# A top-64 softmax whose masking moves from VectorE to ScalarE and GpSimd

### What does this kernel compute?

```python
h = edge_filter(x)                              # 256 tokens x 256 features per image
h = h + attn(layernorm(h))
h = h + ffn(layernorm(h))

def attn(x):                                    # 16 heads of 64, 4 memory keys
    q, k, v = project(x); k, v = with_memory(k, v)
    q, k = l2norm(q), l2norm(k)
    dots = einsum('bhid,bhjd->bhij', q, k) * 10.0
    dots = einsum('hg,bgij->bhij', W_pre_th, dots)
    dots = where(causal, mask_value, dots)      # future keys
    top = top_k(dots, 64)[0]
    vk = top[..., -1:]
    dots = where(dots < vk, mask_value, dots)   # all under the 64th largest
    attn = softmax(dots, axis=-1)
    attn = einsum('hg,bgij->bhij', W_post_th, attn)
    out = einsum('bhij,bhjd->bhid', attn, v) * head_scale
    return (out * sigmoid(x @ Wg + bg)) @ Wo
```

### Which lines change?

VectorE no longer multiplies the exponentials by a comparison. Instead it gives a bias from the cut (one small TENSOR_SCALAR for a pair); ScalarE takes Relu(+-2^70 * (score - cut)), which is zero for kept scores and huge for others; GpSimd subtracts it from the scores (adds it to negated ones); ScalarE takes the exponential of the result and sums it in the same instruction. Negated scores are made by ScalarE as it copies them, not by VectorE. The product of the mixing matrix and the inverse sums moves from ScalarE to GpSimd. The exponentials come one slot later and the post products two slots behind the pair, after the score products; a pair's inverse stands in the third or sixth round of a later search of VectorE, by that search's length. The tile for the input image becomes a part of the tile `wide`.

```diff
 WARM_UP = 10
 TAKEN = -3e38
+LOWEST = -3e38
+STEEP = 2.0 ** 70
...
-    0: (("prev", "values", 0, 3), ("cur", "softmax"), ("prev", "values", 3, 4), ("prev", "gate_heads", 0, 3),
-        ("prev", "move_h"), ("prev", "gate_heads", 3, 4), ("next", "load_x"), ("cur", "v", 0, 1), ("next", "gray")),
-    1: (("cur", "v", 1, 4), ("cur", "softmax"), ("cur", "keep_h")),
-    2: (("cur", "softmax"), ("cur", "v", 4, 5), ("next", "edges", 0, 1)),
+    0: (("cur", "softmax"), ("next", "load_x"), ("next", "gray")),
+    1: (("prev", "values", 0, 3), ("cur", "softmax"), ("prev", "values", 3, 4), ("prev", "gate_heads", 0, 3),
+        ("prev", "move_h"), ("prev", "gate_heads", 3, 4), ("cur", "v", 0, 2)),
+    2: (("cur", "softmax"), ("cur", "keep_h"), ("cur", "v", 2, 5), ("next", "edges", 0, 1)),
...
+    def before(s, n, order):
+        return ((s - n) % NP, order if s >= n else ORDER)
...
+    def rounds(p):
+        return max(plan(2 * p + k)[1] for k in range(2))
+    def inverted_in(s, order):
+        return s if s + 1 == NP or rounds(order[s + 1]) >= 7 else s + 1
+    def inverted_early(s, order, first):
+        if s == 0:
+            return [] if first or inverted_in(NP - 1, ORDER) == NP - 1 else [NP - 1]
+        return [s - 1] if inverted_in(s - 1, order) == s else []
+    def inverted_late(s, order, last):
+        return [s] if inverted_in(s, order) == s else []
+    def negated(p):
+        return any(plan(2 * p + k)[0] == "low" for k in range(2))
...
-        x_in = sb("x_in", [P, C, TT, D])
...
+        under = sb("under", [P, 2, J])
+        spare = sb("spare", [P, 3, N])
...
+        x_in = wide[:, 2:2 + C * TT, :].rearrange("p (c t) d -> p c t d", c=C)
         squares = {"q": wide, "k": heads_t}
-        k_spread = x_in[:, 0, :, 0:P]
-        sum_rows = {"q": x_in[:, 1, 0], "k": x_in[:, 1, 1]}
+        k_spread = spare[:, 0].rearrange("p (t n) -> p t n", t=TT)
...
                 for k in range(2):
                     n = cols(2 * order[s] + k)
                     own = scores[:, s % 4, k, n - R:n]
-                    pool.tensor_tensor(own, own, future[:], ALU.add).then_inc(scores_ready, 1)
+                    pool.tensor_tensor(own, own, future[:], ALU.subtract if negated(order[s]) else ALU.add).then_inc(scores_ready, 1)
+            def drop(s, order):
+                for k in range(2):
+                    kind = plan(2 * order[s] + k)[0]
+                    if kind == "all":
+                        continue
+                    n = cols(2 * order[s] + k)
+                    kept = under[:, k, 0:n]
+                    pool.wait_ge(under_ready, tally(under_ready))
+                    pool.tensor_tensor(kept, scores[:, s % 4, k, 0:n], kept, ALU.add if kind == "low" else ALU.subtract
+                                       ).then_inc(kept_ready, 1)
+            def normalise_mix(s):
+                pool.wait_ge(inv_ready, tally(inv_ready))
+                for k in range(2):
+                    pool.tensor_scalar(mix_n[:, s % 2, k, :], post_mix[:], inv_total[:, s % 4, k:k + 1], 1.0, ALU.mult, ALU.mult
+                                       ).then_inc(mix_ready, 1)
...
                 if s + AHEAD < NP or not last:
                     mask_future(*later(s, AHEAD, order))
+                drop(s, order)
                 if s + AHEAD + 1 < NP or not last:
                     scale_rows(*later(s, AHEAD + 1, order))
+                for n in inverted_early(s, order, first) + inverted_late(s, order, last):
+                    normalise_mix(n)
...
-                if not (s == 0 and first):
-                    post_products(*before(s, order))
                 if s + AHEAD < NP or not last:
                     score_products(*later(s, AHEAD, order))
+                if s >= 2 or not first:
+                    post_products(*before(s, 2, order))
...
-            run(pe, tally.settle, prologue, background, core, lambda: post_products(NP - 1, LAST_ORDER))
+            run(pe, tally.settle, prologue, background, core, lambda: [post_products(s, LAST_ORDER) for s in (NP - 2, NP - 1)])
...
-                act.wait_ge(scores_free, tally(scores_free))
                 r = s % 2
+                sign = -1.0 if negated(order[s]) else 1.0
                 act.wait_ge(score_full[r], tally(score_full[r]))
                 for at, ks, n in score_parts(order[s]):
-                    ins = act.copy(scores[:, s % 4, ks[0]:ks[-1] + 1, 0:n],
-                                   score_ps[r][:, at:at + len(ks) * n].rearrange("p (k n) -> p k n", n=n))
+                    ins = act.mul(scores[:, s % 4, ks[0]:ks[-1] + 1, 0:n],
+                                  score_ps[r][:, at:at + len(ks) * n].rearrange("p (k n) -> p k n", n=n), sign)
...
-                act.wait_ge(max_ready, tally(max_ready))
-                for k in range(2):
-                    b = 2 * order[s] + k
-                    n = cols(b)
-                    kind = plan(b)[0]
-                    act.activation(probs[:, s % 2, k, 0:n], scores[:, s % 4, k, 0:n], ACT.Exp,
-                                   bias=neg_max[:, s % 2, k:k + 1], scale=-1.0 if kind == "low" else 1.0,
-                                   accum_out=total[:, s % 2, k:k + 1] if kind == "all" else None).then_inc(exp_ready, 1)
-            def normalise_mix(s, order):
-                act.wait_ge(inv_ready, tally(inv_ready))
-                for k in range(2):
-                    act.mul(mix_n[:, s % 2, k, :], post_mix[:], inv_total[:, s % 2, k:k + 1]).then_inc(mix_ready, 1)
+                p = order[s]
+                kinds = [plan(2 * p + k)[0] for k in range(2)]
+                sign = -1.0 if negated(p) else 1.0
+                views = [(scores[:, s % 4, k, 0:cols(2 * p + k)], under[:, k, 0:cols(2 * p + k)]) for k in range(2)]
+                whole = kinds.count("all")
+                if whole:
+                    act.wait_ge(all_ready, tally(all_ready, whole))
+                if whole < 2:
+                    act.wait_ge(cut_ready, tally(cut_ready))
+                for k, (src, dst) in enumerate(views):
+                    if kinds[k] != "all":
+                        act.activation(dst, src, ACT.Relu, bias=cut_bias[:, s % 4, k:k + 1],
+                                       scale=STEEP if kinds[k] == "low" else -STEEP).then_inc(under_ready, 1)
+                for k, (src, kept) in enumerate(views):
+                    if kinds[k] != "all":
+                        act.wait_ge(kept_ready, tally(kept_ready))
+                    act.activation(probs[:, s % 2, k, 0:cols(2 * p + k)], src if kinds[k] == "all" else kept, ACT.Exp, bias=neg_max[:, s % 4, k:k + 1], scale=sign,
+                                   accum_out=total[:, s % 4, k:k + 1]).then_inc(exp_ready, 1)
...
-                    exponentials(0, order)
                     return
-                if not (s == 0 and first):
-                    copy_probs(*before(s, order))
                 if s + AHEAD < NP or not last:
                     copy_scores(*later(s, AHEAD, order))
-                at["slot"], at["order"], at["more"] = s, order, s + 1 < NP or not last
+                if s >= 2 or not first:
+                    copy_probs(*before(s, 2, order))
+                at["slot"], at["order"], at["first"] = s, order, first
...
+                        act.wait_ge(wide_free, tally(wide_free))
                     act.dma_start(x_in[:], x[i + 1].rearrange("c (t p) d -> p c t d", p=P)).then_inc(x_here, 16)
                 if step == "softmax":
-                    normalise_mix(at["slot"], at["order"])
-                    if at["more"]:
...
             def find_max(s, order):
+                plans, src, _ = views(s, order)
                 dve.wait_ge(scores_ready, tally(scores_ready, 2))
-                for k, src in enumerate(views(s, order)[1]):
-                    dve.max(top8[:, s % 2, k, :], src).then_inc(max_step[k], 1)
-            def give_max(s, order):
-                plans, src, _ = views(s, order)
                 for k in range(2):
-                    dve.wait_ge(max_step[k], tally(max_step[k]))
-                    if plans[k][0] == "low":
-                        dve.tensor_scalar(src[k], src[k], -1.0, None, ALU.mult).then_inc(max_step[k], 1)
-                for k in range(2):
-                    if plans[k][0] == "low":
-                        dve.wait_ge(max_step[k], tally(max_step[k]))
-                dve.tensor_scalar(neg_max[:, s % 2, :], top8[:, s % 2, :, 0], -1.0, None, ALU.mult).then_inc(max_ready, 1)
+                    if plans[k][0] == "top":
+                        dve.max(top8[:, s % 4, k, :], src[k]).then_inc(max_step[k], 1)
+                    elif negated(order[s]):
+                        dve.tensor_reduce(neg_max[:, s % 4, k:k + 1], src[k], AXIS.X, ALU.min
+                                          ).then_inc(max_step[k] if plans[k][0] == "low" else all_ready, 1)
+                    else:
```

(109 more changed lines are left out.)

### What does the profiler show before the change?

The page is one execution under the profiler, slowest core; times in us unless marked ns, Lnnn a source line. Parts: engine busy times, 40 slices in busy tenths (PEclk is TensorE's granted clock), DMA queues, the critical chain, the costliest instruction groups (busy, mean ns, idle before and its releaser), DMA issues.

```text
span 570.5 us, 10346 instructions; the slowest of 8 cores (562.7 to 570.5 us)
## 1 busy us (share of the span) xinstructions
PE 472.4 (83%) x2598; PEld 341.9 (60%) x2598; DVE 456.0 (80%) x2375; ACT 283.5 (50%) x910; POOL 175.6 (31%) x344
## 2 busy tenths in 40 slices
PE   5896777948968899889599999988699688678986
PEld 4575644637645446776478546756577456457865
DVE  5310645999996979899998699999988999899911
ACT  1045583526666335657575266565771454634301
POOL 2414332422464142215811143228411211321001
PEclk9588797987976699999879999999789899589998
DMA  5830123100101221111011311111011001210000
GB/s 200 258 129 17 17 39 76 30 12 15 20 1 22 36 65 22 25 29 20 11 19 23 92 21 19 27 20 21 8 30 39 16 15 19 45 16 2 19 10 9
DMA packets 26483, 21.61 MB, mean 38 GB/s; under 512 B 9588, under 2 KB 25140, under 8 KB 26432
## 3 DMA queue, kind: packets, MB, share of 16 engines
q1 hardware_dynamic: 22464, 15.75, 13.7%
q10 hardware_dynamic: 3968, 5.31, 2.9%
HBM read 10.83 MB, written 1.05 MB: 21 GB/s over the span
## 4 chain that ended last, share of the span: by engine, by line
PE 37%; DVE 37%; ACT 10%; issue 5%; POOL 5%; DMA 3%; SPq 1%; ACTq 0%; DVEq 0%; POOLq 0%
DVE work L1471 14%; DVE cut L1477 12%; PE pt_ps L792 5%; PE bank L880 3%; PE score_ps L777 3%; PE bank L824 3%; PE bank L1052 3%; DVE probs L1493 3%; PE bank L1003 3%; PE bank L956 2%; PE bank L844 2%; DMA by_row<-dots 2%; DVE work L1461 2%; PE bank L983 2%; DVE top L1437 2%
## 5 line engine op out<-in xcount | busy, mean ns | idle before, releaser
L1477 DVE MAX8 cut<-work 128x8 f32<-128x132 f32 (+20 forms) x588 | 171.4, 331 | 0.4
L1471 DVE MATCH_REPLACE8 work<-cut,work 128x244 f32<-128x244 f32 (+20 forms) x492 | 159.0, 330 | 0.0
L792 PE MATMUL pt_ps<-mix_n,probs 128*128 128x128 f32 (+16 forms) x400 | 72.7, 308 | 24.9 <-ACT mix_n L1163 24.7
L623 POOL TENSOR_TENSOR scores<-scores,future 128x8 f32<-128x8 f32 x128 | 23.8, 207 | 213.7 <-ACTq L1143 211.8
L792 PEld LDWEIGHTS pt_ps<-mix_n,probs 128*128 128x128 f32 (+16 forms) x400 | 48.7, 168 | 55.6 <-ACT mix_n L1163 37.5
L1437 DVE MAX8 top<-scores 128x8 f32<-128x44 f32 (+31 forms) x128 | 31.3, 286 | 56.0 <-POOL scores L623 48.9
L1163 ACT ACTIVATE mix_n<-post_mix,inv_total 128x128 f32<-128x128 f32 x128 | 44.4, 395 | 59.1 <-DVE inv_total L1503 51.2
L777 PE MATMUL score_ps<-by_row,pre_mix 128*128 128x232 f32 (+16 forms) x136 | 52.7, 480 | 12.3 <-POOL by_row L636 12.0
L1177 ACT COPY pt<-pt_ps 128x128 f32<-128x128 f32 (+14 forms) x196 | 40.8, 265 | 44.0 <-PE pt_ps L792 40.8
L636 POOL TENSOR_TENSOR by_row<-by_row,k_rows 128x448 f32<-128x448 f32 (+12 forms) x64 | 49.0, 766 | 34.9 <-DMA by_row<-dots 34.7
L880 PE MATMUL bank<-k_t,q_t 64*128 64x132 f32 (+1 forms) x256 | 44.5, 436 | 16.4 <-ACT wide L1333 9.7
(11 more groups left out here) (181 smaller groups left out, 809.6 us busy)
## 6 DMA issues: line engine op xcount, KB each, us to landing
x_in<-in_x_dram ACTq DMA_DIRECT2D x3, 768.0 KB, 5.5
w_sb<-in_L_ffn_w_dram SPq DMA_DIRECT2D x2, 1024.0 KB, 16.9
by_row<-dots SPq DMA_DIRECT2D x8, 130.0 KB
wq_sb<-in_L_attn_Wq_dram ACTq DMA_DIRECT2D x1, 1024.0 KB, 11.3
wk_sb<-in_L_attn_Wk_dram ACTq DMA_DIRECT2D x1, 1024.0 KB, 12.5
wv_sb<-in_L_attn_Wv_dram SPq DMA_DIRECT2D x1, 1024.0 KB, 6.7
wo_sb<-in_L_attn_Wo_dram SPq DMA_DIRECT2D x1, 1024.0 KB, 13.2
wg_sb<-in_L_attn_Wg_dram SPq DMA_DIRECT2D x1, 1024.0 KB, 14.4
```

The lines of the kernel that those rows point to most:

```text
L792: last_mm = pe.matmul(pt_ps[k][0:j1 - j0, P * t:P * t + P], probs[:, s % 2, k, j0:j1], mix_n[:, s % 2, k, :], start=True, stop=True)
L1471: dve.match_replace(wrk[k], cut8[:, k, :], src[k] if r == 1 else wrk[k], TAKEN).then_inc(block_step[k], 1)
L1477: dve.max(cut8[:, k, :], wrk[k]).then_inc(block_step[k], 1)
```

### How fast was the old version?

| what | value |
|---|---|
| median of 3 runs | 575.58 us (575.49 to 581.43) |
| the profiled execution, its own time | 572.24 us |
| span of the profiled core (slowest of 8; the others 562.7 to 570.2) | 570.5 us |
| busy: TensorE matmuls | 472.4 us, 83% |
| busy: VectorE | 456.0 us, 80% |
| busy: ScalarE | 283.5 us, 50% |
| busy: GpSimd | 175.6 us, 31% |
| chain that ended last, by engine | TensorE 37%, VectorE 37%, ScalarE 10%, issue 5%, GpSimd 5%, DMA 3% |

### Did it help?

New time over old: 1.127, so slower.

The changed kernel takes 651.35 us (median of 4, 649.58 to 665.46) where the kernel before, run beside it, takes 577.39 us (575.49 to 581.43): a ratio of 1.127, 95% interval 1.120 to 1.134. It is 74 us slower. Executions in which one die of the chip ran at a lower clock than the other are left out of the ratio and of the numbers of the experiments, so that some of these have a single execution and no interval; without its one such execution the changed kernel's median is 650.92 us.

What follows compares the result with a forecast made beforehand. TensorE was taken as the bound once VectorE was relieved: its 409 us plus 51 of its 76 idle us give 460 of 485, about 25 us saved. Forecast 548 us, 8 times in 10 between 532 and 563 us.

Steps and rivals of the forecast that it cites:

- VectorE is the engine that is late: From 60 to 545 us VectorE, busy 437 us, sheds 47.6 us and falls to about 389, under TensorE's 409.
- ScalarE and GpSimd have room: ScalarE swaps mixing products for 100 Relus; GpSimd, busy 154 of 485 us, gets about 100 us more.
- TensorE's waits for the normalised mixing matrix, 24.7 us, go: With the post products a slot later, TensorE's 24.7 us of waits for that matrix should mostly go.
- The way to a slower kernel: GpSimd's late work stalls ScalarE and TensorE: 0.6 us for each of 64 pairs, 38 us, near 586; slower by over 1%: 0.10.

### Why was the prediction wrong?

The forecast was 548 us, some 27 us less than before; the changed kernel takes 651.35 us, 74 us more. The main cause of the measured outcome is the second slot of lag (the post products two slots behind their pair instead of one) together with the schedule and the buffers that it asks for, which were not tried one by one. Put alone on the kernel before, it makes that take 615.85 us (one execution), where it takes 575.11 to 582.21 us beside it: 34 to 41 us. The masking by ScalarE and GpSimd costs another 28 us on top (650.92 us against 622.59 us with the masking put back on VectorE). The order of the products and the mixing product on GpSimd, put alone on the kernel before, cost nothing (574.38 us, one execution). The two prices make 62 to 69 of the 74 us; the rest is open, and the exponentials' later slot was not measured by itself.

*What the lag does at an image's start.* The timeline of the kernel before, where image 3 begins (start, duration, engine, instruction, idle before it and what ended that):

```profile
315.00 0.88 PE L824 MATMUL bank<-pt,v_sb 128*64 128x256 f32 x8
...
320.26 0.26 DVE L1437 MAX8 top<-scores 128x8 f32<-128x12 f32 x2 [4.70 <-issue]
...
321.55 2.48 DVE L1539 SCALAR_TENSOR_TENSOR heads_t<-gate_t,bank 128x512 f32<-128x512 f32 x4
...
323.21 1.98 PE L956 MATMUL bank<-wv_sb,xn_t 128*128 128x512 f32 x4
```

The values of the image before (`pt,v_sb`) start at 315.00, before VectorE goes on at 320.26 to the image's second pair, which is so short that it needs no search; so VectorE gates the heads at once, and TensorE goes on to the projection of the new values (`wv_sb,xn_t`). VectorE stood for 4.70 us ahead of 320.26 with no releaser in the trace, but TensorE ran the values through that pause. The same place in the kernel before with the lag alone:

```profile
335.21 0.44 PE L779 MATMUL score_ps<-by_row,pre_mix 128*128 128x72 f32 x2 [0.79 <-POOL by_row L638]
...
338.31 0.26 DVE L1445 MAX8 top<-scores 128x8 f32<-128x12 f32 x2 [4.77 <-issue]
...
339.60 0.41 ACT L1165 ACTIVATE mix_n<-post_mix,inv_total 128x128 f32<-128x128 f32 x1 [5.28 <-DVE inv_total L1511]
...
340.79 0.55 ACT L1179 COPY pt<-pt_ps 124x128 f32<-124x128 f32 x3
...
341.45 1.58 PE L826 MATMUL bank<-pt,v_sb 128*64 128x256 f32 x8 [5.80 <-ACT pt L1179]
...
354.19 1.57 PE L826 MATMUL bank<-pt,v_sb 128*64 128x256 f32 x8
```

The last pair's post products now come a slot later, so the values do too. The image's first slot is left with no other work for TensorE; the copies that they need (340.79) stand on ScalarE behind a mixing product that waits for VectorE's inverse (339.60), which comes only after a pause of 4.77 us, and TensorE has waited 5.80 us. Then the same eight matmuls take 1.57 instead of 0.88 us: after that wait the clock is at the lower of its two levels, 1.2 instead of 2.4 GHz, all through the values (the stretch ahead of the wait and that of the values: its length, busy us of PE, PEld, DVE, ACT and POOL, then the granted clock, 1.00 and 0.50):

```profile
331.00:335.65 4.65, 3.86 (x20) 2.17 (x18) 2.54 (x9) 1.39 (x5) 0.64 (x3) 1.00 0.16 56
...
341.40:356.00 14.60, 14.55 (x96) 8.58 (x96) 11.24 (x45) 1.53 (x5) 6.21 (x9) 0.50 0.17 56
```

So the values take 14.6 us, where the kernel before has 8.2 us at a granted clock of 1.00. VectorE's pause is not needed for this. It stands at the third image alone; at the second image of the same run the inverse came late because of the search, and the values waited and ran at the lower clock all the same:

```profile
201.65 0.26 DVE L1445 MAX8 top<-scores 128x8 f32<-128x12 f32 x2 [0.32 <-issue]
...
204.78 1.57 PE L826 MATMUL bank<-pt,v_sb 128*64 128x256 f32 x8 [4.10 <-ACT pt L1179]
```

These two image starts took 30.2 and 30.0 us, against 21.7 and 19.6 before. At the last image the wait was 3.02 us, the clock came back among the values, and the start took 22.1 us against 21.3. Over the whole span, 34.9 of the 42.4 us between the two executions are TensorE busy for longer with the same 2598 matmuls (507.3 us at a mean granted clock of 0.830, against 472.4 at 0.895; over all eight cores 482.6 to 507.3, against 464.6 to 472.4): most of what the lag costs shows as a lower clock. In the changed kernel the path is longer still:

```profile
355.55 0.25 DVE L1503 TENSOR_REDUCE neg_max<-scores 128x1 f32<-128x12 f32 x2 [6.87 <-issue]
...
355.93 0.91 ACT L1214 ACTIVATE under<-scores,cut_bias 128x252 f32<-128x252 f32 x2 [9.23 <-DVE cut_bias L1551]
...
356.51 1.42 POOL L666 TENSOR_TENSOR under<-scores,under 128x252 f32<-128x252 f32 x2 [9.42 <-ACT under L1214]
...
357.90 0.31 POOL L687 TENSOR_TENSOR by_row<-by_row,k_rows 128x64 f32<-128x64 f32 x1
...
358.27 0.70 PE L831 MATMUL score_ps<-by_row,pre_mix 128*128 128x72 f32 x2 [12.02 <-POOL by_row L687]
```

Read upward: TensorE waited 12.02 us for a row scaling of 0.31 us, which stood behind the subtraction, which waited for Relu, which waited for the cut's bias, which VectorE gave only after a pause of 6.87 us. The search had ended ahead of that pause, which is more than half of the 12.02 us. With the masking put back on VectorE it is yet another wait that ends last there:

```profile
338.72 0.25 DVE L1493 TENSOR_REDUCE neg_max<-scores 128x1 f32<-128x12 f32 x2 [5.66 <-issue]
...
351.24 2.46 DVE L1591 SCALAR_TENSOR_TENSOR heads_t<-gate_t,bank 128x512 f32<-128x512 f32 x4
351.96 5.68 PE L1011 MATMUL bank<-wv_sb,xn_t 128*128 128x512 f32 x8 [9.90 <-DVE heads_t L1591]
```

The gating of the heads, moved to the second slot with the values, now stands behind the search of the third pair, a long one, and TensorE waits 9.90 us for the banks. The Trainium skill says on the page Perfetto Trace Analysis, section "Per-instruction lifecycle: what the profiler-reported window actually captures", that ScalarE, VectorE and GpSimd are strict first-in-first-out; this trace agrees for VectorE, the 2.46 us of gating start only when the search is over.

*What the masking path adds.* Most of its 28 us lies inside the images (365.6 us, against 343.0 with the masking back on VectorE, 22.6 of the 32.3 us between those two profiled spans). A pair's probabilities need cut, Relu, subtraction, exponential and inverse, in turns of three engines, where before all that follows the cut, up to the inverse, was VectorE's. Making the row scaling independent of it (647.34 us), moving the inverse a slot on (648.18 us) or both (641.78 and 647.37 us) shifted the wait without ending it; only taking the subtraction away (616.15 us) or putting the masking back on VectorE (622.59 us) gave it back. That the length of this path is the cause, rather than some other effect of the subtraction, fits all these runs but was not measured by itself.

The steps of the prediction:

- *VectorE is the engine that is late, so what leaves it is gained, until TensorE limits at 409 us of work between 60 and 545 us.* The load did fall, by 34.5 instead of about 48 us in the whole span, but this is the step that failed: neither engine was bound by its load alone. They take turns pair by pair, and while VectorE's work shrank by 34.5 us, its idle time in the span grew by 113 us. Nor is TensorE's busy time fixed: the same matmuls took 513.6 instead of 472.4 us, at a mean clock of 0.816 instead of 0.895. Of the 79 us between the two profiled spans 41 are TensorE busy for longer, 37 idle.
- *ScalarE and GpSimd have room.* In busy time, yes: GpSimd got 93.7 us more, about the 100 estimated. But the argument was of load, and the price is in the hand-overs. The Trainium skill's GPSIMD Engine Reference, section "3. Performance versus the Vector engine", gives GpSimd about twice VectorE's time for an fp32 addition of two tensors of 2048 elements. Here, with shorter operands and not the same operation on both, no such gap shows: GpSimd's subtractions took 51.2 us, VectorE's products with their accumulator reads 47.6 us, so slowness of GpSimd was not the price either.
- *TensorE's waits for the normalised mixing matrix, 24.7 us, go.* They did (2.4 us are left with the lag alone), but what hid them, the second slot of lag, was counted as free, without a reason. Its schedule moves the values out of the image's first slot; that term, 34 to 41 us, was missing from the sum, and it is the largest.
- *The way to a slower kernel, GpSimd's row scaling late and ScalarE waiting between Relu and exponential, at 0.6 us a pair, 38 us in all.* These waits are there (69.9 and 29.3 us). Setting the row scaling free gained under 4 us at the median, so that half was not the cause; the hand-over was, for without the subtraction the kernel is 35 us faster, near the 38 us named. So the prediction had seen the smaller price, as its unlikely case, and not the larger one.

### What carries over to other kernels?

Before work is moved off a busy engine, follow one item through all engines: a step that goes out to two other engines and comes back costs their queues' waits, and busy shares do not show that. Extra pipeline depth is not free where the items come in groups: at the end of each group something (here the values and the gating) waits for the last item, and the question is what the idle engine does meanwhile and which long job stands ahead of it in each queue. If removing the largest wait leaves the time as it was, look for the wait that took its place before calling it the cause.

### What did the runs show of the hardware that was not expected?

An exponential that sums as it goes has a second instruction behind it on ScalarE: 186 ns each, 18.6 us for 100 of them, where VectorE's accumulator read took 80 ns. An idle gap can cost more than itself: behind a wait of 5.80 us the values at an image's start took 14.6 us at the lower clock level, 6.4 us more than the 8.2 us at the higher one. And at the third image, where the kernel's loop over the images goes back to its start, VectorE stood 4.70 us (before), 4.77 (the lag alone), 5.66 (masking back on VectorE) and 6.87 (changed) ahead of the second pair's maximum with no releaser in the trace, but 0.2 to 0.7 us at the second image in the same four kernels; what it waits for was not tried.
